# Transposing attention probabilities in two row halves of 64 instead of one tile of 128

### What does this kernel compute?

```python
q = split_heads(inputs @ Wq)
k = split_heads(inputs @ Wk)
v = split_heads(inputs @ Wv)
position_bias = compute_bias(rel_emb, qlen, qlen)
scores = jnp.einsum('bnqd,bnkd->bnqk', q, k) + position_bias
attn = jax.nn.softmax(scores, axis=-1)
hidden = jnp.einsum('bnqk,bnkd->bnqd', attn, v)
...
return hidden @ Wo
```

### Which lines change?

Each transposed piece is now made by two instructions of 64 query rows, in the upper and the lower row half of the array. Bank 0 takes queries 0 to 63 of both heads and bank 1 queries 64 to 127. The eight pieces of a tile become 16 instructions; each loads 64 rows x 128 columns of `p` and streams a 64 x 64 corner of the identity. Transposes of a tile wait for both moves of the tile before, and VectorE's move now waits for the transposes of both heads. Both moves copy as many elements as before, in runs of 64.

```diff
@@ turns(n, t), TensorE
                     u = unit(n, t, h)
                     pe.wait_ge(expd, u + 1)
-                    if u >= 2:
-                        pe.wait_ge(moved[h], u // 2)
-                    turn(nc, turn_ps[h], [p[:, u % RING, j * P:(j + 1) * P] for j in range(TPS)], k.ident).then_inc(turned, 1)
+                    if h == 0 and u >= 2:
+                        pe.wait_ge(moved[0], u // 2)
+                        pe.wait_ge(moved[1], u // 2)
+                    for j in range(TPS):
+                        at = (h * TPS + j) * HALF
+                        for r in range(2):
+                            ins = nc.tensor.transpose(turn_ps[r][:, at:at + HALF], p[rows[r], u % RING, j * P:(j + 1) * P],
+                                                      k.ident[rows[r], rows[r]])
+                    ins.then_inc(turned, 1)
@@ move(n, t), ScalarE
-                nc.scalar.copy(pT[n % 2][:, 1, :, t * P:(t + 1) * P],
-                               turn_ps[1][:].rearrange("p (j n) -> p j n", n=P)).then_inc(moved[1], 1)
+                nc.scalar.copy(pT[n % 2][:, :, :, t * P + HALF:(t + 1) * P],
+                               turn_ps[1][:].rearrange("p (h j n) -> p h j n", h=2, j=TPS)).then_inc(moved[1], 1)
@@ move(n, t), VectorE
-                u = unit(n, t, 0)
+                u = unit(n, t, 1)
                 dve.wait_ge(turned, u + 1)
...
-                nc.vector.tensor_copy(pT[n % 2][:, 0, :, t * P:(t + 1) * P],
-                                      turn_ps[0][:].rearrange("p (j n) -> p j n", n=P)).then_inc(moved[0], 1)
+                nc.vector.tensor_copy(pT[n % 2][:, :, :, t * P:t * P + HALF],
+                                      turn_ps[0][:].rearrange("p (h j n) -> p h j n", h=2, j=TPS)).then_inc(moved[0], 1)
```

### What did one profiled run look like?

One profiled execution on the slowest core, in us unless ns is written; L12 is line 12 of the kernel. 1 busy time (PEld: TensorE's weight loads), 2 busy tenths in 40 slices (PEclk: granted clock), 3 DMA queues, 4 the chain that ended last, 5 costly groups with the idle time before them and its releaser, 6 DMA issues. The chain is left out here.

```text
span 2392.0 us, 41930 instructions
## 1 busy us (share of the span) xinstructions
PE 2006.3 (84%) x14166; PEld 1299.0 (54%) x14166; DVE 1449.0 (61%) x4134; ACT 1190.0 (50%) x2452; POOL 447.5 (19%) x528
## 2 busy tenths in 40 slices
PE   3434998658689999999999999999789169999988
PEld 3222996537555555555555555555488034444547
DVE  4676223553267676777777676777556555777715
ACT  1221553334446666666666666666333304566653
POOL 0064451143511111111110000000046220000000
PEclk9966998878889999999999999999999656999989
DMA  3221772046550000000000000001077232232101
GB/s 125 89 81 52 262 266 97 10 142 216 179 148 23 9 9 10 10 10 10 10 6 1 1 1 1 1 1 54 10 248 239 76 122 67 90 102 81 52 4 36
DMA packets 118796, 176.49 MB, mean 74 GB/s; under 512 B 16184, under 2 KB 76704, under 8 KB 118144
## 3 DMA queue, kind: packets, MB, share of 16 engines
q1 hardware_dynamic: 107248, 146.56, 19.1%
q0 software_dynamic: 10912, 22.53, 2.8%
q10 hardware_dynamic: 432, 4.79, 0.5%
HBM read 66.87 MB, written 43.62 MB: 46 GB/s over the span
## 5 line engine op out<-in xcount | busy, mean ns | idle before, releaser
L1877 ACT ACTIVATE t_p<-t_p,t_low 128x512 f32<-128x512 f32 x512 | 369.3, 721 | 333.4 <-DVE t_low L1948 333.2
L1948 DVE CUSTOM_DVE_ANT_0 t_p<-bank,L_skewed 128x512 f32<-128x512 f32 x512 | 332.6, 687 | 277.0 <-PE bank L1770 277.0
L148 PE MATMUL pair<-ident,t_p 128*128 128x128 f32 x2048 | 279.8, 280 | 0.0
L148 PEld LDWEIGHTS pair<-ident,t_p 128*128 128x128 f32 x2048 | 218.9, 140 | 94.6 <-issue 92.4
L2285 ACT ACTIVATE alibi_p<-pair 128x1024 f32<-128x1024 f32 (+1 forms) x192 | 168.0, 883 | 137.9 <-PE pair L2172 137.5
L2027 POOL COPY t_wide<-t_inverse 128x512 f32<-128x512 f32 x64 | 39.1, 611 | 891.4 <-DVE t_inverse L1964 882.6
L2344 DVE CUSTOM_DVE_ANT_0 alibi_junk<-bank,alibi_later 128x512 bf16<-128x512 f32 (+1 forms) x256 | 150.6, 622 | 75.5 <-PE bank L2184 72.7
L1770 PEld LDWEIGHTS bank<-t_k_hi,t_q_hi 64*128 64x128 f32 x512 | 47.7, 183 | 161.5 <-issue 149.6
L2184 PE MATMUL bank<-alibi_k_aug,alibi_q_aug 32*128 32x512 f32 (+1 forms) x256 | 104.8, 542 | 34.2 <-DMA alibi_k_aug<-aug_k 16.5
L1770 PE MATMUL bank<-t_k_hi,t_q_hi 64*128 64x512 f32 x512 | 128.4, 498 | 3.5 <-DVE t_low L1948 3.2
L1792 PE MATMUL pair<-t_pT,t_v 128*64 128x512 f32 x512 | 123.8, 605 | 1.5 <-DVE t_hT L1971 1.5
(11 more groups left out here) (541 smaller groups left out, 4361.6 us busy)
## 6 DMA issues: line engine op xcount, KB each, us to landing
L0moe_w<-L_packed SPq DMA_DIRECT2D x43, 578.0 KB
L2moe_w<-L_skewed SPq DMA_DIRECT2D x43, 450.0 KB
L1moe_w<-L_packed SPq DMA_DIRECT2D x27, 578.0 KB, 3.4
alibi_q_aug<-aug_q SPq DMA_DIRECT2D x8, 1024.0 KB, 7.4
alibi_k_aug<-aug_k SPq DMA_DIRECT2D x8, 1024.0 KB, 7.5
L_skewed<-bias_table SPq DMA_DIRECT2D x16, 448.0 KB, 11.2
slots<-g ACTq DMA_DIRECT2D x3, 1560.0 KB, 9.8
L0shared_rows<-answers SPq DMA_DIRECT2D x8, 512.0 KB, 4.3
```

Source lines behind the costliest of these rows:

```text
L148: last = nc.tensor.transpose(out[0:piece.shape[1], j * P:j * P + piece.shape[0]], piece, ident[0:piece.shape[0], 0:piece.shape[0]])
L1877: nc.scalar.activation(p[:, u % RING, :], p[:, u % RING, :], ACT.Exp, bias=low[:, u % 16:u % 16 + 1], scale=-1.0, accum_out=sums[:, n % 2, ...
L1948: nc.vector.tensor_tensor_reduce(out=p[:, u % RING, :], in0=score_ps[h][:], in1=skewed[:, (n % PAIRS) * 2 + h, start:start + SEQ], scale=- ...
```

### How fast was the old version?

| | |
|---|---|
| time, median of 3 (lowest, highest) | 2381.34 us (2378.12, 2381.67) |
| profiled execution: its own time, span | 2394.13 us, 2392.0 us |
| busy in the whole span: PE, PEld, DVE, ACT | 2006.3, 1299.0, 1449.0, 1190.0 us |
| window 1100 to 1500 us, inside layer 2's attention: PE, PEld, DVE, ACT busy | 400.00, 227.72, 284.40, 262.42 us |
| granted TensorE clock in that window | 1.00 of full speed |
| transposes of `p`, whole span: matmuls, weight loads (mean of one) | x2048 each, 280 ns and 140 ns |
| VectorE's copy and ScalarE's copy of a turned bank (mean of one) | 686 ns and 565 ns |

### Did it help?

Faster: a run takes 3.6% less time than it did.

The changed kernel takes 2298.75 us (median of four runs) against 2381.51 us for the kernel before, run beside it. One of the four fell into a slower state (2345.14 us, granted clock 0.864 against 0.913 to 0.915) and is left out of the ratio: 0.964, 95% interval 0.9602 to 0.9679. The other three have a median of 2296.31 us, about 85 us less than before.

A forecast was written before the change was run, and what follows sets the result against it. TensorE was taken to bound layer 2's attention. Savings of 102 us (transposes) and 19 us (tile shape), less 13 us given back, made 108 us; the forecast was 2273 us, range 2240 to 2350.

The forecast's parts named there:

- transposes: 4 blocks: In layer 2's attention, eight half-height pairs take about 0.5 us a block, not 0.92: 0.40 us saved 256 times, 102 us.
- tile shape: Around score pairs, transposes, q's and the output product: two gaps net go each step, 0.3 us in 64 steps, 19 us.
- What bounds the stage: In layer 2's attention TensorE sets the pace, busy all 400 us, against 284.4 us for VectorE and 262.4 for ScalarE.
- Streaming against loading: Full-height transposes are paced by streaming 128 columns, 105 ns; loads occupy only about 53 ns; half height streams 53 ns.
- Side by side: In the transposes, the two row halves run together as pairs of score products do, a pair taking 55 to 70 ns.
- The give-back: With shorter transpose blocks the second head's exponent is sometimes late: 0.2 us a step back, 13 us in all.
- The waits: Both moves must now finish before the next transposes, but they had ended 0.8 us or more ahead.
- The other side: Halves do not overlap, each load stands bare: 1.70 us a block, about 2580 us; chance of slower 0.11.

### Why was the prediction right, and which term was off?

The main cause: a half-height transpose streams 64 columns of the identity instead of 128, and the two row halves of the array work at the same time, so that a pair comes every 62 ns where a full-height transpose came every 109. With the halves kept apart by a semaphore, and everything else as in the change, the kernel took 2473.01 us; with them together, 2298.75 us; before, 2381.51 us. About a third of what keeping them apart added to a block was the wait itself (0.27 of 0.76 us); the rest, the pieces one after another, would by itself have cost an estimated 127 us, more than the change gained. With the lower half's transposes left out altogether it took 2302.43 us, and this attention 872.1 us against 872.9: they are free beside the upper half's.

An ordinary step of this attention (53 of the 63 intervals) went from 15.33 to 13.95 us, taken from start to start of VectorE's scaling of the hidden sums. Its 1.38 us split like this, each value read from the timeline:

| | us a step | x 64, us | predicted, us |
|---|---|---|---|
| transposes: 4 blocks, first to last start 0.82 to 0.44 us | -1.52 | -97 | -102 |
| tile shape: blocks 2 and 3 save 0.14 and 0.15 us more than that, 1 and 4 save 0.04 and 0.05 us less | -0.20 | -13 | -19 |
| the second tile's mix waits for VectorE: 1.16 us in place of 0.82 from score pair to mix | +0.34 | +22 | +13 |
| sum | -1.38 | -88 | -108 |

The attention as a whole lost 80.7 us: 53 ordinary intervals lost 73, the 7 in which the output is summed as well lost 6, and the last 3 lost 2. The column for 64 steps is high by the difference.

- **What bounds the stage.** Right: TensorE, busy in 400 of 400 us before and still in 391.24 of 400 after.
- **Streaming against loading.** Right for the full height. The prediction took the full-height transpose to be paced by its 128 streamed columns (about 105 ns), with its weight load busy for only about 53 ns behind the latency, and so a half-height pair at 55 to 70 ns. Transposes in layer 3's attention that load 32 columns in place of 128 and stream the same 128 come every 109 ns too, so the load was not the limit; their loads take 97 ns against 141 (medians), from which 128 columns occupy an estimated 59 ns. A pair came every 62 ns. Whether streaming (an estimated 53 ns) or the load (59) sets that pace, no run separates.
- **Side by side.** Right, by the two runs above. The Trainium skill's page "TensorEngine Tiling (Array Packing)", Tiling Modes, Key Properties, says that different tiles can execute weight loads and matmuls in parallel; the trace agrees, 16 half-height pieces in 0.66 us and 8 of one half in 0.65.
- **Tile shape.** Right in kind, too large by half: 0.3 us a step was forecast, 0.20 measured. Where the shape stays the same, as now from scores to transposes, the first load is hidden: the transposes start 0.23 us after the last score pair, not 0.33, which is 0.10 us less and not the 0.15 that the prediction took. Where it changes, the next load no longer starts ahead: the q product's load began 0.10 us before its first matmul and now begins with it, and the two matmuls take 1.13 us instead of 1.02. The Trainium skill's page "TensorEngine Tiling (Array Packing)", Tiling Modes, Key Properties, says that a change of tiling mode drains the engine; these gaps agree with it. The cut between this term and the first is not sharp: inside a block the first two starts lay 0.164 us apart and the others 0.109, and now the pairs' lie 0.055 and 0.062 apart. So about 0.06 us of the 0.38 a block is the hidden first load as well; counted here, the shape gave some 29 us and the faster pace 81.
- **The give-back.** This step failed. The prediction had the second head's exponent come late, 0.2 us a step, and checked the slack of the moves (the copies of the turned banks, 0.8 us), but not that of every other operation that TensorE waits for. The transposes waited 0.3 us in all for exponents, and their loads 1.6 where they had waited 1.9. It was VectorE's scaling of the hidden sums, queued behind the cuts of q, that had ended 0.65 us ahead of the mix and now ends too late for it: 18.3 us of waits, where there were 1.5. With that scaling moved ahead of the cuts the waits fell back to 1.5 us, this attention lost another 15.7 us and the kernel took 2286.34 us. That the forecast 13 us came near these 15.7 is luck: they were set down for another wait.
- **A part that was not in the sum.** Once in eight steps the output is summed and turned. Such a step went from 15.76 to 14.92 us, 0.54 us short of the gain of the others, 7 times, about 4 us; TensorE's wait for VectorE's copy of the sum (`t_sT`) rose from 0.8 to 3.0 us. The rest of the 4 is not explained.
- **The waits.** Right that they cost nothing: the kernel before with the change's tighter waits alone took 2380.19 us, ratio 0.9992 (0.9969 to 1.0015), and in the changed kernel's trace no transpose waits for a move.
- **The other side.** The prediction put the case in which the halves do not overlap at about 2580 us. Forced apart they took 2473 us: each half keeps its pace of 62 ns a piece, not the 106 of a load and a stream one after the other, so a block took 1.35 us to the next product, not 1.70.

### What carries over to other kernels?

A run of f32 transposes that is paced by its streamed identity can be cut by rows: two half-height transposes in the two halves stream half the columns each and ran at the same time here, 62 ns a pair in place of 109 ns a piece, if the copies behind can take the layout that this gives (here each half wrote a PSUM bank of its own). A half alone was no faster than the pair, so without the overlap the cut would have lost time. Put them next to work of the same tile shape, and count each change of shape. When a block on the engine that sets the pace gets shorter, list every operation of the others that it waits for with its slack, the ones off the path as well; here VectorE's 0.65 us of slack ran out, and its program order put right gave back 16 us.

### What was not expected of the hardware?

The program's order does not bind the two row halves to each other. Four upper pieces followed by four lower ones cost only 6.5 us more in this attention than pieces by turns (879.4 against 872.9 us; the kernel took 2309.79 us): the halves still started in pairs 62 ns apart, one slot out of step, and a piece of the next head started ahead of one that stood before it in the program. Whoever wants them apart, or relies on their order, needs a semaphore.

A lone half-height transpose is no quicker than a pair: with one half unused the pieces still came every 62 ns (8 in 0.65 us), so the pace belongs to each half by itself.
